# A decoder layer on one core: attention scores from stacked fp16 parts in one pass

### What is the reference?

```python
q = _bitlinear(x, w_q).reshape(B, S, H, D).transpose(0, 2, 1, 3)     # B=4 S=512 H=16 D=32
k = _bitlinear(x, w_k).reshape(B, S, H, D).transpose(0, 2, 1, 3)
v = _bitlinear(x, w_v).reshape(B, S, H, D).transpose(0, 2, 1, 3)
attn = jnp.einsum('bhsd,bhtd->bhst', q, k) / np.sqrt(D)
attn = jnp.where(causal[None, None], attn, NEG_INF)
attn = jax.nn.softmax(attn, axis=-1)
out = jnp.einsum('bhst,bhtd->bhsd', attn, v)
...
def step(state, xs):                      # the scan, beside the attention in the same turns
    d_t, B_t, C_t, u_t = xs
    dA = jnp.exp(d_t[..., None] * A)
    state = state * dA + (d_t * u_t)[..., None] * B_t[:, None, :]
    y_t = jnp.einsum('ben,bn->be', state, C_t)
    return (state, y_t)
```

### Which lines change?

The scores of both kinds come from the same operands. q and k of a turn are projected one turn ahead (steps 2 and 5). VectorE scales each into `pT`, ScalarE writes its fp16 rounding (high part), VectorE the fp16 difference (low part). SyncE stores the two parts in DRAM and reads them back four times, so that each head has 128 rows: q as high, high, low, low and k as high, low, high, low, over 32 channels each. One fp16 product over 128 rows then replaces the two-pass fp32 product, and another the bf16 product of the row maxima; the factor `cqk` moves into the exponential. The masked copies of q, the bf16 copies and `headm` go. The C buffers go from 8 to 4, the step-size chain and the row maxima are spread over earlier steps, and the first q and k are projected, split and stacked ahead of the first turn.

```diff
-MAX_STEP = [[m for m in range(16) if 1 + m // 3 == n] for n in range(NST)]
+MAX_STEP = [[0, 1], [2, 3, 4], [5, 6], [7, 8], [9, 10], [11, 12], [13, 14, 15]] + [[]] * 9
-QZ_STEP = {3: [0], 4: [1], 10: [2], 12: [3]}
+DT_STEP, Q_STEP, K_STEP = 0, 2, 5
-DELTA_STEP = [7, 9, 10, 12, 13]
+DELTA_STEP = [4, 5, 6, 7, 8]
-NDA, NDB, NBB, NCC, NH, NHC, NPT = 2, 4, 4, 8, 4, 4, 3
+NDA, NDB, NBB, NCC, NH, NHC, NPT = 2, 4, 4, 4, 4, 4, 3
+Q_PARTS, K_PARTS = (0, 0, 1, 1), (0, 1, 0, 1)
...
+        q_st = take("q_st", [P, 2, HG, S], F16, 8 * KB)
+        k_st = at("k_st", 126 * KB, [P, 2, HG, S], F16)
+        parts = at("parts", 86 * KB, [P, 2, S], F16)
+        parts_0 = at("parts_0", 124 * KB, [P, 2, S], F16)
+        q_parts, k_parts = (nc.dram_tensor(n, (P, 2, S), F16, kind="Internal").ap() for n in ("q_parts", "k_parts"))
... SyncE
+            def parts_out(to, staged):
+                sp.dma_start(to, staged[:]).then_inc(d_parts, 16)
+
+            def stack(to, which, staged, done):
+                for r, part in enumerate(which):
+                    sp.dma_start(to[r * HD:(r + 1) * HD], staged[:, part].rearrange("(h d) t -> d h t", d=HD)).then_inc(done, 16)
+
+            sp.wait_ge(d_zero, 16)
+            sp.wait_ge(q_lo, 1)
+            parts_out(q_parts, parts)
+            sp.wait_ge(k_lo, 1)
+            parts_out(k_parts, parts_0)
+            sp.wait_ge(d_parts, 32)
+            stack(q_st[:, 0], Q_PARTS, q_parts, d_q)
+            stack(k_st[:, 0], K_PARTS, k_parts, d_k)
... in load_turn, after the loads of B and C of step n
+                    if n == Q_STEP + 1:
+                        sp.wait_ge(q_lo, it + 2)
+                        sp.wait_ge(d_q, it * 64 + 64)
+                        parts_out(q_parts, parts)
+                    if len(steps) < NST:
+                        continue
+                    if n == Q_STEP + 2:
+                        sp.wait_ge(d_parts, it * 32 + 48)
+                        apart(sp, sp_steps)
+                        stack(q_st[:, (it + 1) % 2], Q_PARTS, q_parts, d_q)
+                    if n == K_STEP + 1:
+                        sp.wait_ge(k_lo, it + 2)
+                        sp.wait_ge(d_k, it * 64 + 64)
+                        parts_out(k_parts, parts)
+                    if n == K_STEP + 2:
+                        sp.wait_ge(d_parts, it * 32 + 64)
+                        apart(sp, sp_steps)
+                        stack(k_st[:, (it + 1) % 2], K_PARTS, k_parts, d_k)
... ScalarE, step n
-                        nc.scalar.activation(q16[:], qf[:], ACT.Copy).then_inc(q16_done, 1)
-                        nc.scalar.activation(k16[:], kf[:], ACT.Copy).then_inc(k16_done, 1)
-                        nc.scalar.activation(qz[hh % 2][:], qf[:], ACT.Copy, scale=headm[:, hh:hh + 1]).then_inc(qz_done, 1)
+                    if n == Q_STEP:
+                        act.wait_ge(q_ev, it + 2)
+                        act.wait_ge(d_parts, it * 32 + 32)
+                        apart(act, act_steps)
+                        nc.scalar.activation(parts[:, 0], pT[:, 0], ACT.Copy).then_inc(q_hi, 1)
+                    if n == K_STEP:
+                        act.wait_ge(k_ev, it + 2)
+                        act.wait_ge(d_parts, it * 32 + 48)
+                        apart(act, act_steps)
+                        nc.scalar.activation(parts[:, 0], pT[:, 1], ACT.Copy).then_inc(k_hi, 1)
-                    if 4 <= n < 8:
-                        softplus_mid((it + 1) % NG, it + 2, (it + 1) % 2, n - 4)
+                    if 1 <= n < 5:
+                        softplus_mid((it + 1) % NG, it + 2, (it + 1) % 2, n - 1)
-                        nc.scalar.activation(pT[:, i % NPT, 0:w], ps_sc[i % 2][:, 0:w], ACT.Exp).then_inc(exp_done, 1)
+                        nc.scalar.activation(pT[:, i % NPT, 0:w], ps_sc[i % 2][:, 0:w], ACT.Exp, scale=cqk[:, 0:1]).then_inc(exp_done, 1)
... TensorE
+            def project_qk(w, to, nx, done):
+                for k in range(KT):
+                    last = mm(to, wT[:, w, k, bass.ds(nx % NG * P, P)], xqT[:, k, bass.ds(nx // NG * S, S)],
+                              start=k == 0, stop=k == KT - 1)
+                last.then_inc(done, 1)
... in scores(m) and scores_t(i)
-                    mm(ps_max[m % 3][:, 0:w], q16[r, qt * P:(qt + 1) * P], k16[r, 0:w],
+                    mm(ps_max[m % 3][:, 0:w], q_st[:, it % 2, hh, qt * P:(qt + 1) * P], k_st[:, it % 2, hh, 0:w],
                        start=True, stop=False, skip_group_check=True)
-                    mm(ps_sc[i % 2][:, 0:w], kf[:, kt * P:(kt + 1) * P], qz[hh % 2][:, kt * P:S],
+                    mm(ps_sc[i % 2][:, 0:w], k_st[:, it % 2, hh, kt * P:(kt + 1) * P], q_st[:, it % 2, hh, kt * P:S],
                        start=True, stop=False, skip_group_check=True)
... in step n (the projections of q and k leave step 0, that of the step size leaves step 3)
+                    if n == DT_STEP:
+                        pe.wait_ge(o_ev, it * HG + 1)
+                        pe.wait_ge(q_ev, it + 1)
+                        pe.wait_ge(dtw_ev, it + 1)
+                        mm(ps_misc[:], dt_wc[:], xd[:, bass.ds((it + 1) % TURNS // NG * S, S)],
+                           start=True, stop=True).then_inc(dt_ps, 1)
+                    if n == Q_STEP:
+                        pe.wait_ge(dt_abs, it + 2)
+                        pe.wait_ge(dt_relu, it + 2)
+                        project_qk(0, ps_misc[:], (it + 1) % TURNS, q_ps)
+                    if n == K_STEP:
+                        pe.wait_ge(q_ev, it + 2)
+                        project_qk(1, ps_misc[:], (it + 1) % TURNS, k_ps)
... VectorE, after the scan of step n
+                    if n == Q_STEP:
+                        dve.wait_ge(q_ps, it + 2)
+                        dve.wait_ge(pv_done, it * 16 + NPT)
+                        v.tensor_tensor(pT[:, 0], ps_misc[:], scale_row[:, bass.ts(nb, S)], ALU.mult).then_inc(q_ev, 1)
+                    if n == Q_STEP + 1:
+                        dve.wait_ge(q_hi, it + 2)
+                        v.tensor_tensor(parts[:, 1], pT[:, 0], parts[:, 0], ALU.subtract).then_inc(q_lo, 1)
+                    if n == K_STEP:
+                        dve.wait_ge(k_ps, it + 2)
+                        v.tensor_tensor(pT[:, 1], ps_misc[:], scale_row[:, bass.ts(nb, S)], ALU.mult).then_inc(k_ev, 1)
+                    if n == K_STEP + 1:
+                        dve.wait_ge(k_hi, it + 2)
+                        v.tensor_tensor(parts[:, 1], pT[:, 1], parts[:, 0], ALU.subtract).then_inc(k_lo, 1)
```

More of the change, by code:

```diff
@@ L138, in decoder_layer @@
         Bs = [take(f"Bs{s}", [P, S], F32, 2 * KB) for s in range(AHEAD, NBB)]
-        Cs = [take(f"Cs{s}", [P, S], F32, 2 * KB) for s in range(AHEAD, NCC)]
         hC = take("hC", [P, NHC, S], F32, NHC * 2 * KB)
[L141 to L146, removed]
+        h = take("h", [P, NH, S], F32, NH * 2 * KB)
+        q_st = take("q_st", [P, 2, HG, S], F16, 8 * KB)
         vf = take("vf", [P, TB, HG, HD + 1], F32, 2112)
@@ L198, in decoder_layer @@
         onesB = take("onesB", [P, P], BF16, 256)
-        headm = take("headm", [P, HG], F32, 32)
-        Cs = [take(f"Cs{s}", [P, S], F32, 2 * KB) for s in range(AHEAD)] + Cs
+        Cs = [take(f"Cs{s}", [P, S], F32, 2 * KB) for s in range(AHEAD)] + [at("Cs3", 124 * KB, [P, S], F32)]
         Bs = [take("Bs0", [P, S], F32, 2 * KB)] + [at(f"Bs{s}", (118 + 2 * s) * KB, [P, S], F32) for s in range(1, AHEAD)] + Bs
@@ L308, in decoder_layer @@
             sem, ("f_in", "f_inev", "f_conv", "f_silu", "f_xd", "f_xdev", "f_tap"))
-        d_rows = [sem(f"d_rows{b}") for b in range(NB)]
+        d_rows = [sem("d_rows0"), sem("d_rows1")]
         d_B = [sem(f"d_B{s}") for s in range(NBB)]
@@ L320, in decoder_layer @@
                   "mT_ps", "mT_ev"))
-        q16_done, k16_done, qz_done = sem("q16_done"), sem("k16_done"), sem("qz_done")
+        q_hi, q_lo, k_hi, k_lo, d_q, d_k = map(sem, ("q_hi", "q_lo", "k_hi", "k_lo", "d_q", "d_k"))
+        d_parts, sp_steps = sem("d_parts"), sem("sp_steps")
         st_ps, exp_done, pv_done, o_ev, dtw_ev = map(sem, ("st_ps", "exp_done", "pv_done", "o_ev", "dtw_ev"))
@@ L380, in _ @@
             sp.dma_start(c_shift[:], k_shift).then_inc(d_const, 16)
-            sp.dma_start(headm[:], k_head).then_inc(d_const, 16)
             sp.dma_start(par[:], ssm_par.rearrange("(g p) c -> p g c", p=P)).then_inc(d_ssm, 16)
@@ L405, in _ @@
                 sp.wait_ge(f_xdev, b + 2)
-                sp.dma_start(bc_rows[:, b * S:(b + 1) * S], xd[0:NBC, b * S:(b + 1) * S]).then_inc(d_rows[b], 16)
+                sp.dma_start(bc_rows[:, b * S:(b + 1) * S], xd[0:NBC, b * S:(b + 1) * S]).then_inc(d_rows[b > 0], 16)
                 if b == 0:
@@ L411, in _ @@
                         load_C(n, 0)
-            for b in range(1, NB):
-                sp.wait_ge(d_rows[b], 16)
+            sp.wait_ge(d_rows[1], 16 * (NB - 1))
             sp.wait_ge(f_silu, NB * NG + 2)
@@ L430, in _ @@
```

(75 more changed lines are left out.)

5 lines of the change are left out of this document (removed).

### Where does the old version spend its time?

How to read it: one execution, slowest core, us unless ns; L and a number is a source line. 1 busy time by engine, 2 the same in 40 slices (tenths; PEclk the granted TensorE clock), 3 DMA queues, 4 the chain that set the end, 5 groups by cost and what they waited for, 6 DMA issues and landing times.

```text
span 1479.9 us, 25580 instructions
## 1 busy us (share of the span) xinstructions
PE 1141.2 (77%) x6504; PEld 752.2 (51%) x6505; DVE 895.7 (61%) x1553; ACT 659.7 (45%) x1192; POOL 676.5 (46%) x561
## 2 busy tenths in 40 slices
PE   2577897998988888888888899766560089999980
PEld 1233655664664665565566566444350056666650
DVE  5995577567567657657756755757757533444336
ACT  4565555554554555455455455534345622222210
POOL 0005775675676577577567667620004701111110
PEclk9687968976886996787798687786655589999995
DMA  9903564564555556455556555544333422222218
GB/s 345 303 4 116 163 171 150 149 183 142 146 174 156 151 153 174 136 162 175 148 145 188 156 134 164 156 161 159 107 117 113 163 79 83 77 83 83 85 64 340
DMA packets 116742, 220.36 MB, mean 149 GB/s; under 512 B 13121, under 2 KB 21825, under 8 KB 116721
## 3 DMA queue, kind: packets, MB, share of 16 engines
q1 hardware_dynamic: 108736, 197.28, 44.5%
q0 software_dynamic: 5680, 18.65, 3.4%
q10 hardware_dynamic: 2304, 4.20, 0.7%
HBM read 186.72 MB, written 33.36 MB: 149 GB/s over the span
## 4 chain that ended last, share of the span: by engine, by line
PE 61%; DVE 16%; issue 13%; ACT 4%; DMA 2%; DVEq 1%; SPq 1%; ACTq 1%; POOL 1%; POOLq 0%
PE bank L981 12%; PE bank L994 9%; PE bank L947 7%; PE bank L1161 5%; PE bank L1143 5%; PE bank L1144 5%; PE bank L965 4%; DVE h L1311 3%; PE bank L984 3%; PE bank L967 2%; PE bank L1044 2%; DVE mx L1322 2%; DVE dBu L1294 1%; DMA o_r<-pair_y 1%; PE bank L1131 1%
## 5 line engine op out<-in xcount | busy, mean ns | idle before, releaser
L529 POOL TENSOR_TENSOR hC<-h,Cs 128x512 f32<-128x512 f32 x256 | 324.2, 1269 | 263.8 <-DVE h L1311 260.2
L1311 DVE TENSOR_TENSOR_SCAN h<-bank,dBu 128x512 f32<-128x512 f32 x256 | 307.5, 1212 | 35.5 <-ACT bank L711 33.6
L711 ACT ACTIVATE bank<-delta,negA 128x512 f32 x256 | 177.0, 691 | 217.3 <-DVE h L1311 217.3
L981 PE MATMUL bank<-qz,kf 128*128 128x512 f32 (+3 forms) x512 | 214.4, 503 | 14.4 <-issue 14.4
L947 PE MATMUL bank<-identF,hC 128*128 128x128 f32 x1024 | 191.2, 322 | 0.0
L748 ACT ACTIVATE pT<-bank 128x512 f32<-128x512 f32 (+3 forms) x256 | 111.8, 437 | 175.3 <-PE bank L984 173.8
L994 PEld LDWEIGHTS bank<-vf,pT 128*128 128x128 f32 x1280 | 174.3, 195 | 1.2
L994 PE MATMUL bank<-vf,pT 128*128 128x33 f32 x1280 | 170.5, 266 | 0.0
L522 POOL TENSOR_TENSOR dBu<-du,Bs 128x512 f32<-128x512 f32 x128 | 162.4, 1269 | 7.1 <-POOL sp_ab L505 3.1
L947 PEld LDWEIGHTS bank<-identF,hC 128*128 128x128 f32 x1024 | 145.3, 176 | 21.7 <-issue 21.7
L1322 DVE TENSOR_REDUCE mx<-bank 128x1 f32<-128x128 f32 (+3 forms) x256 | 115.2, 480 | 53.5 <-PE bank L967 52.2
(11 more groups left out here) (220 smaller groups left out, 1801.1 us busy)
## 6 DMA issues: line engine op xcount, KB each, us to landing
Bs<-bc_rows SPq DMA_DIRECT2D x256, 256.0 KB, 3.8
Cs<-bc_rows SPq DMA_DIRECT2D x256, 256.0 KB, 4.0
slots_x<-zeros SPq DMA_DIRECT2D x1, 10023.0 KB, 38.1
e_x<-slots_x SPq DMA_DIRECT2D x39, 257.0 KB, 3.1
o_r<-pair_y SPq DMA_DIRECT2D x16, 512.0 KB, 10.7
wg<-in_wg_t SPq DMA_DIRECT2D x8, 704.0 KB, 9.3
wu<-in_wu_t SPq DMA_DIRECT2D x8, 704.0 KB, 8.7
w_stage<-in_w_attn_t SPq DMA_DIRECT2D x4, 1024.0 KB, 9.2
```

The costliest lines, as they stand in the source:

```text
L529: nc.gpsimd.tensor_tensor(hC[:, n % NHC], h[:, n % NH], Cs[n % NCC][:], ALU.mult).then_inc(hC_done, 1)
L711: nc.scalar.activation(ps_dA[(n + 2) % NDA][:], delta[:, nx % 2], ACT.Exp, scale=negA[:, nx % NG, (n + 2) % NST:(n + 2) % NST + 1]).then_i ...
L981: mm(ps_sc[i % 2][:, 0:w], kf[:, kt * P:(kt + 1) * P], qz[hh % 2][:, kt * P:S], start=True, stop=False, skip_group_check=True)
L1311: v.tensor_tensor_scan(h[:, n % NH], ps_dA[n % NDA][:], dBu[:, n % NDB], 0.0, ALU.mult, ALU.add).then_inc(scan_done, 1)
```

### What were the times without the change?

| | |
|---|---|
| time, median of 3 runs | 1479.12 us (1478.42 to 1479.5) |
| the profiled execution: its own time, its span | 1481.74 us, 1479.9 us |
| mean granted clock of TensorE | 0.801 of full speed |
| busy: TensorE, VectorE, GpSimd, ScalarE | 77%, 61%, 46%, 45% of the span |
| chain that ended last | TensorE 61%, VectorE 16%, issue 13%, ScalarE 4%, DMA 2% |
| moved by DMA | 220.36 MB, 149 GB/s over the span |

### What was predicted before the run?

TensorE was taken to set the pace in the second half of a turn, VectorE nearly full in the first. 112 - 24 - 22 + 26 - 10 - 16 gave 66 us saved: 1412 us, between 1382 and 1448.

### Faster or slower?

The kernel now needs 8.7% more time.

The kernel became slower: 1614.43 us (median of 4 runs, 1596.38 to 1621.61) against 1479.31 us before; the ratio is 1.0872, with a 95% interval of 1.0781 to 1.0963. Ratios are taken from runs in the chip's faster state alone, here without that of 1621.61 us, while medians are of all runs. The profiled execution took 1596.38 us, its span is 1594.5 us, and the mean granted clock of TensorE is 0.737, where it was 0.801.

What follows compares the result with a forecast made beforehand.

Steps and rivals of the forecast that it cites:

- 16 us for SyncE's waits and the loads: SyncE queue stops until parts land, C loads lose half their buffers, loads land in about 4 us: 1 us a turn lost.
- The rival that I named: SyncE's waits and 1.5 MB more traffic hold B and C loads back 6 us a turn: about 1500 us; slower, chance 0.11.
- 112 us of fp32 products leave the path: Second half of a turn, TensorE: shorter score products save up to 1.7 us a head, 7 us a turn, 112 us in all.
- 24 that I gave back: Exponentials, scans and products with C keep their time, close at 4.3 us a head: 1.5 us a turn, 24 us, lost again.
- the head's 6.00 us: Second half of a turn: TensorE, without a gap, takes 6.00 us from one head's 128x512 score product to the next.
- The C buffers halved: C loads lose half of their buffers; counted within the 1 us a turn, 16 us, allowed for SyncE's waits and loads.
- Row maxima one step earlier recover 26 us: First half of a turn: maxima starting one step earlier recover perhaps half of their 52 us of waiting for TensorE.
- Two subtractions, 22 us: First half of a turn: nearly full VectorE gets two subtractions a turn, each like the 0.68 us scaling, costing 22 us.
- 10 us for a later start: The first turn waits for projections, parts and stacking before it starts, costing 10 us.

### Why was the prediction wrong?

The forecast was 1412 us, faster; measured were 1614.43 us, against 1479.31 us before. The main cause of the outcome is that the loads of the B and C rows became slow through where these rows lie in DRAM after the change. Two edits that leave every engine's work as it is show it. With the two new DRAM tensors declared behind the rows of B and C instead of ahead of them, the kernel took 1546.89 us, the waits for B fell from 414 to 49.5 us, and a B load landed in 4.0 us instead of 6.8. With the rows 9728 instead of 8192 bytes apart, it took 1518.78 us. That is 68 and 96 of the 135 us. The same pitch in the kernel before changed nothing (ratio 0.9999). The DMA packets of 2 KB, most of which are of these loads, say the same: in the four traced kernels with the new tensors ahead of rows 8192 bytes apart their mean time was 150 to 171 ns, without the new traffic too (153 and 164 ns), and in the seven others 106 to 118 ns (worked out from the traces between 250 and 1000 us).

Most of the cost shows as time at TensorE's lower clock. A turn grew by 7.5 us, 3.2 in its first half and 4.5 in its second, which forms the transposed scores. Counted at full clock, the second half shrank from 26.3 to 21.7 us (length times granted clock, means over 15 turns). But 22.2 us of it, instead of 4.2, passed at the lower clock, half the full one; 18.0 us more of that cost 9.0 us. With the wider pitch it was 11.3 us.

Point by point:

- **16 us for SyncE's waits and the loads: the step that failed by most, and that turned a gain into a loss.** I took the loads to land in about 4 us, as before, and allowed 1 us a turn. They landed in 6.8 and 6.1 us, and the wider pitch alone gave back 96 us. The rival that I named, SyncE's waits and the traffic at 6 us a turn, was not far off in size: both taken out of the turns left 1549.58 us, 65 us less, some 4 us a turn. But it had no place for where the rows lie: with all of the traffic there, the loads landed in 4.0 us once the tensors lay elsewhere, and with none of it they still took 5.0. What place and traffic took from the time overlaps and was not split. With the same traffic stored and read several steps later the kernel took 1578.36 us.
- **112 us of fp32 products leave the path, less 24 that I gave back: failed too.** The size of the work was right, its price was not. With a one-pass product alone in the kernel before (bf16, without low parts), and nothing else of the change, the time fell by 33 us, to 1448.31, not by 88. A second half lost 6.0 us of work counted at full clock, and 2.9 us of time, because TensorE spent 10.7 us of it at its lower clock instead of 4.2. I took the head's 6.00 us from a stretch at full clock and assumed that the clock would stay. The exponentials and scans, for which I gave back 24 us, did not set the pace: TensorE was busy for 25.20 of a second half's 25.78 us.
- **The C buffers halved: right to give it little in the kernel before, open in the changed one.** The kernel before with 4 of them took 1478.1 us. But a B load then goes out 6.6 us ahead of its use instead of 11.1, which would be too little for loads that land in 6.8 us; the change with 8 of them was not run.
- **Row maxima one step earlier recover 26 us: wrong in sign.** They waited 50.8 us for TensorE, as against 52.2. The second one now stands ahead of the scan of step 1 on VectorE, and waits for ScalarE to take v out of the bank: 2.5 us of idle time in one turn. With the maxima back at steps 1 to 6, in the kernel without part traffic, the first half of a turn fell from 29.3 to 26.5 us and the time by 33 us, to 1516.45, although the loads landed later there (6.1 us) than without that edit (5.0).
- **Two subtractions, 22 us: too little.** That of q took 0.67 us, as forecast, that of k 1.28 us on average, together 31 us in 16 turns; what they cost in time was not tried apart.
- **10 us for a later start: about right.** The first scan begins at 130.1 us instead of 128.1, and the first turn took 67.1 us, 6 us more than the mean turn.

What stays: the parts do not add up. With the wider pitch and the maxima back together the kernel took 1512.4 us, only 6 us less than with the pitch alone, less than the runs of one kernel differ; the first half fell, and the second then spent 15.8 us instead of 11.3 at the lower clock. The kernel with the tensors declared last has the faster loads and is still 28 us slower than that with the wider pitch, with 16.6 us at the lower clock against 11.3. Within that one kernel the clock was low for 10 us of one second half (26.2 us long) and for 27 of another (33.3 us). Why was not settled, so a part of such differences may be chance, and how late loads turn into time at the lower clock is not shown step by step. Nor were the addresses of the tensors seen: that the place matters is shown, how it slows a load is not. The 64 us from the best of the corrected kernels (1512.4 us) to the product alone (1448.31 us) are not split further.

### What carries over to other kernels?

When work leaves an engine whose granted clock changes with what it does, as TensorE's did here, price what is left at both levels of the clock; length times granted clock, taken stretch by stretch, tells how much work really went. A change that declares a new DRAM tensor can move those behind it: when loads that it does not touch land later, try its place or a pitch before blaming traffic. Buffers that can be halved at no cost may still be the slack that slower loads would need: look at how far ahead of their use the loads go out, not only at the time. On an in-order engine, work that is moved earlier moves its waits ahead of all that stands behind it.

### What was unexpected of the hardware?

Loads of 256 KB that queue behind one another landed 0.72 us apart before and 1.65 us apart after the change (medians of the distance to the landing before, worked out from the traces between 250 and 1000 us, for loads issued at least 1.8 us ahead of that landing). With the tensors declared last they landed 0.81 us apart, with the wider pitch 0.92, and without the part traffic, but with the new tensors still ahead, 1.34.

TensorE stayed at its lower clock through stretches in which it was busy without a gap: 3.00 of 3.00 us, twice, at 0.50, with the one-pass product alone. In the whole change the granted clock of one second half was 0.67 over 33.29 us:

```profile
650.50:683.79 33.29, 29.22 (x183) 24.76 (x183) 14.21 (x22) 14.23 (x27) 18.54 (x15) 0.67 0.87 168
```

The second half at full clock would take 33.29 x 0.67 = 22.3 us, against 26.4 before: in the whole change, too, the work had gone, and the time had not.

VectorE's subtraction of the parts of k took 0.67 us in some turns and up to 1.76 in others. In the 10 turns in which it took 1.2 us or more, a product of GpSimd had begun 0.06 to 0.60 us before it, and it ended about 0.55 us after that product. In 5 of the others it began up to 0.04 us ahead of that product, which then took 1.75 to 1.77 us instead of 1.26. Of these two instructions, one held the other up; why was not tried.
